# GpSimd takes a clip and an addition, and SP issues one of the stores

### What is the reference?

```python
def binarize(x): return jnp.where(x >= 0, 1.0, -1.0)
def bconv3x3(x, w): # 3x3, stride 1, padding 1, on binarize(x) and binarize(w)
...
def _L0_conv_ref(x, w1, w2, ...):
    x_act, x_idle = (x[:, :P], x[:, P:])
    residual = x_act
    out = bn(bconv3x3(x_act, w1, stride=1), bn1_gamma, bn1_beta, bn1_mean, bn1_var)
    out = hardtanh(out + residual)                      # clip to -1..1
    x_idle = x_idle + move0_bias[None, :, None, None]
    out = channel_shuffle(jnp.concatenate([out, x_idle], axis=1))
    x_act2, x_idle2 = (out[:, :P], out[:, P:])
    residual = x_act2
    out = bn(bconv3x3(x_act2, w2, stride=1), bn2_gamma, bn2_beta, bn2_mean, bn2_var)
    out = hardtanh(out + residual)
    x_idle2 = x_idle2 + move1_bias[None, :, None, None]
    return channel_shuffle(jnp.concatenate([out, x_idle2], axis=1))
```

### What was edited?

GpSimd clips the second result of images 0 to 29, in two halves, and adds to the pass channels. VectorE no longer does that clip for these images, ScalarE no longer does the addition. GpSimd's clips wait for the low sum of the first convolution of the step before, its pass addition for the second packing. ScalarE's last addition and the store of the image move to step c-4. SP issues the stores of the pass channels, and its loads of a step are reordered.

```diff
--- before.py
+++ after.py
...
@@ -222,6 +224,10 @@
                 sp.wait_ge(moved, image(it, c) + 1)
                 src = x[bass.ds(image(it, c), 1), P:P + HALF, :].rearrange("o i q -> (o i) q")
                 sp.dma_start(main[slot][1::2, :], src).then_inc(mix_in[slot], 16)
+
+            def store_pass(n, slot):
+                dst = out[bass.ds(n, 1), :, 3, :].rearrange("o i (h q) -> (o i) h q", h=2)
+                sp.dma_start(dst, pass_tile[slot][:, :]).then_inc(pass_out[slot], 16)
 
 
             first = x[0:1, 0:P, :].rearrange("o (a i) q -> (o i) a q", a=2)
@@ -241,6 +247,8 @@
                 leaving = image(it, c - 1)
                 if leaving is not None:
                     load_mix(it, c - 1)
+                if image(it, c + 1) is not None and not (peeled and c + 1 < PASS_SLOTS // 2):
+                    load_pass(it, c + 1, reused=not peeled or c + 1 >= PASS_SLOTS)
                 ahead = c + AHEAD_AT_START - 1 if peeled and c < MAIN_SLOTS - AHEAD else c + AHEAD
                 if image(it, ahead) is not None and not (peeled and c == 0) and not (peeled and c < MAIN_SLOTS - AHEAD and ahead >= MAIN_SLOTS):
                     if peeled and ahead == MAIN_SLOTS - 1:
@@ -248,8 +256,9 @@
                         sp.wait_ge(s_signs[0], 1)
                         sp.wait_ge(s_signs[1], 1)
                     load_act(it, ahead, reused=not peeled or ahead >= MAIN_SLOTS)
-                if image(it, c + 1) is not None and not (peeled and c + 1 < PASS_SLOTS // 2):
-                    load_pass(it, c + 1, reused=not peeled or c + 1 >= PASS_SLOTS)
+                if leaving is not None:
+                    sp.wait_ge(pass_added, leaving + 1)
+                    store_pass(leaving, pass_slot(it, c - 1)[0])
 
             for s in range(HIGH_SLOTS):
                 sp.wait_ge(high_out[s], 16 * (IMAGES // HIGH_SLOTS))
@@ -317,12 +326,12 @@
                 nc.vector.scalar_tensor_tensor(out=x_up, in0=bank_view(buffers(k, n)[0]), scalar=gain[:, k:k + 1], in1=x_up,
                                                op0=ALU.mult, op1=ALU.add).then_inc(up_summed[k], 1)
 
-            def clip(k, part, *sums):
+            def clip(k, part, *sums, signal=None):
                 for summed, n in sums:
 
                     dve.wait_ge(summed[k], n + 1)
                 nc.vector.tensor_scalar(part, part, high[:, k:k + 1], low[:, k:k + 1],
-                                        ALU.min, ALU.max).then_inc(clipped[k], 1)
+                                        ALU.min, ALU.max).then_inc(signal or clipped[k], 1)
 
 
             for k in (0, 1):
@@ -402,17 +411,15 @@
                     if in_halves(last):
 
                         sum_low(1, tile, last)
-                        clip(1, rows(tile, HROWS, HROWS), (low_summed, last))
+                        clip(1, rows(tile, HROWS, HROWS), (low_summed, last), signal=clipped_half)
                         sum_up(1, tile, last)
-                        clip(1, rows(tile, 0, HROWS), (up_summed, last))
+                        clip(1, rows(tile, 0, HROWS), (up_summed, last), signal=clipped_half)
                         continue
 
                     sum_up(1, tile, last)
                     sum_low(1, tile, last)
                 if ahead is not None:
                     scale_lower(ahead)
-                if last is not None:
-                    clip(1, tile[:, :], (low_summed, last), (up_summed, last))
                 if ahead is not None:
                     pack(0, ahead)
                 if now is not None:
@@ -524,10 +531,6 @@
                 dst = out[bass.ds(n, 1), :, 1, :].rearrange("o i q -> (o i) q")
                 act_engine.dma_start(dst, high_tile[slot][1::2, :]).then_inc(high_out[slot], 16)
 
-            def store_pass(n, slot):
-                dst = out[bass.ds(n, 1), :, 3, :].rearrange("o i (h q) -> (o i) h q", h=2)
-                act_engine.dma_start(dst, pass_tile[slot][:, :]).then_inc(pass_out[slot], 16)
-
 
             act_engine.wait_ge(s_chain, 1)
             act_engine.wait_ge(s_first, 16)
@@ -553,31 +556,33 @@
                 if leaving is not None:
                     act_engine.wait_ge(moved, leaving + 1)
                     store_high(leaving, high_slot(it, c - 1)[0])
-                    slot, turn = pass_slot(it, c - 1)
-                    act_engine.wait_ge(pass_in[slot], turn * 16 + 16)
-                    nc.scalar.activation(pass_tile[slot][:, :], pass_tile[slot][:, :], ACT.Identity,
-                                         bias=pass_add).then_inc(pass_added, 1)
-                if last is not None:
+                done = image(it, c - 4)
+                if done is not None and not in_halves(done):
+                    act_engine.wait_ge(clipped_low, done + 1)
+                    act_engine.wait_ge(clipped[1], done + 1)
+                    tile = main[main_slot(it, c - 4)[0]]
+                    nc.scalar.activation(tile[:, :], tile[:, :], ACT.Identity,
+                                         bias=clip_bias[:, 1:2]).then_inc(out_final, 1)
+                if in_halves(last):
+                    if last == IMAGES - 2:
+
+                        act_engine.wait_ge(out_final, ended(done))
+                        store_out(done, main_slot(it, c - 4)[0], 0, SIDE)
                     tile = main[main_slot(it, c - 3)[0]]
-                    parts = (rows(tile, HROWS, HROWS), rows(tile, 0, HROWS)) if in_halves(last) else (tile[:, :],)
-                    for part, done in enumerate(parts):
+                    for part, half in enumerate((rows(tile, HROWS, HROWS), rows(tile, 0, HROWS))):
                         if part == 1 and is_last(before):
 
                             round_low(1, before, reused=True)
-                        act_engine.wait_ge(clipped[1], ended(last, part))
-                        nc.scalar.activation(done, done, ACT.Identity,
+                        act_engine.wait_ge(clipped_half, ended(last, part) - (IMAGES - 2))
+                        nc.scalar.activation(half, half, ACT.Identity,
                                              bias=clip_bias[:, 1:2]).then_inc(out_final, 1)
-                        if in_halves(last):
-                            act_engine.wait_ge(out_final, ended(last, part))
-                            store_out(last, main_slot(it, c - 3)[0], (1 - part) * HROWS, HROWS)
+                        act_engine.wait_ge(out_final, ended(last, part))
+                        store_out(last, main_slot(it, c - 3)[0], (1 - part) * HROWS, HROWS)
                 if before is not None and not is_last(before):
                     round_low(1, before, reused=last is not None)
-                if leaving is not None:
-                    act_engine.wait_ge(pass_added, leaving + 1)
-                    store_pass(leaving, pass_slot(it, c - 1)[0])
-                if last is not None and not in_halves(last):
-                    act_engine.wait_ge(out_final, ended(last))
-                    store_out(last, main_slot(it, c - 3)[0], 0, SIDE)
+                if done is not None and not in_halves(done) and not in_halves(last):
+                    act_engine.wait_ge(out_final, ended(done))
+                    store_out(done, main_slot(it, c - 4)[0], 0, SIDE)
 
         @block.gpsimd
         def _(pool):
@@ -593,6 +598,30 @@
                 half = lanes[:, a * HALF:(a + 1) * HALF]
                 nc.gpsimd.affine_select(out=half, in_=half, compare_op=ALU.not_equal, fill=1.0,
                                         base=-a, pattern=[[-2, HALF]], channel_multiplier=1).then_inc(s_lanes, 1)
+
+            def clip_half(part, summed, n):
+                pool.wait_ge(summed[1], n + 1)
+                return nc.gpsimd.tensor_scalar(part, part, high[:, 1:2], low[:, 1:2], ALU.min, ALU.max)
+
+            pool.wait_ge(s_params, 1)
+            for c in range(1, IMAGES + 2):
+                n = c - 4
+                if 0 <= n < IMAGES - 2:
+                    tile = main[n % MAIN_SLOTS]
+                    if c <= IMAGES:
+
+                        pool.wait_ge(low_summed[0], c)
+                    clip_half(rows(tile, HROWS, HROWS), low_summed, n).then_inc(clipped_low, 1)
+                    clip_half(rows(tile, 0, HROWS), up_summed, n).then_inc(clipped[1], 1)
+                n = c - 1
+                if n < IMAGES:
+                    slot = n % PASS_SLOTS
+                    pool.wait_ge(pass_in[slot], n // PASS_SLOTS * 16 + 16)
+                    if c >= 2:
+
+                        pool.wait_ge(packed_ready[1], c - 1)
+                    nc.gpsimd.tensor_scalar(pass_tile[slot][:, :], pass_tile[slot][:, :], pass_add, None,
+                                            ALU.add).then_inc(pass_added, 1)
 
 
 def kernel(x, L0_conv_w1, L0_conv_w2, L0_conv_bn1_gamma, L0_conv_bn1_beta, L0_conv_bn1_mean, L0_conv_bn1_var,
```

(2 more changed lines are left out.)

### Where does the old version spend its time?

The page is one execution under the profiler, slowest core; times in us unless marked ns, Lnnn a source line. Parts: engine busy times, 40 slices in busy tenths (PEclk is TensorE's granted clock), DMA queues, the critical chain, the costliest instruction groups (busy, mean ns, idle before and its releaser), DMA issues. The chain is left out here.

```text
span 529.5 us, 6991 instructions
## 1 busy us (share of the span) xinstructions
PE 457.8 (86%) x2616; PEld 253.9 (48%) x2616; DVE 495.2 (94%) x390; ACT 423.9 (80%) x227; POOL 1.3 (0%) x9
## 2 busy tenths in 40 slices
PE   4997988898888888988888899888888988888680
PEld 2454544455545454545444555454544554444340
DVE  5657999999999999999999999999999999999974
ACT  2564989888888898888889988888898888886644
POOL 0000000000000000000000000000000000000000
PEclk9899999999999999999999999999999999999886
DMA  8999888999999999999999999999999999988774
GB/s 308 430 370 340 326 328 315 409 419 421 416 424 432 420 427 413 424 427 413 423 427 426 427 404 413 429 421 415 427 427 424 423 407 433 423 315 315 279 322 182
DMA packets 24424, 206.81 MB, mean 391 GB/s; under 512 B 3296, under 2 KB 3296, under 8 KB 12512
## 3 DMA queue, kind: packets, MB, share of 16 engines
q1 hardware_dynamic: 12352, 103.95, 49.7%
q10 hardware_dynamic: 12064, 102.77, 45.9%
HBM read 103.95 MB, written 102.76 MB: 390 GB/s over the span
## 5 line engine op out<-in xcount | busy, mean ns | idle before, releaser
L433 PE MATMUL conv<-packed,signs 128*128 128x392 f16 x2304 | 413.7, 335 | 54.3 <-DVE main L317 41.9
L433 PEld LDWEIGHTS conv<-packed,signs 128*128 128x128 f16 x2304 | 223.6, 98 | 234.0 <-issue 66.2
L568 ACT ACTIVATE main<-main,t 128x3136 f32<-128x3136 f32 (+1 forms) x34 | 93.7, 2755 | 60.1 <-DVE main L324 60.1
L317 DVE SCALAR_TENSOR_TENSOR main<-conv,t,main 128x1568 f32<-128x1568 f32 x64 | 118.1, 1846 | 7.0 <-PE conv L443 7.0
L324 DVE TENSOR_SCALAR main<-main,t 128x3136 f32<-128x3136 f32 (+1 forms) x66 | 122.7, 1859 | 0.3
L309 DVE SCALAR_TENSOR_TENSOR main<-low_conv,t,main 128x1568 f32<-128x1568 f16 x64 | 118.0, 1843 | 1.9 <-ACT low_conv L503 1.9
L503 ACT ACTIVATE low_conv<-conv 128x1568 f16<-128x1568 f32 x64 | 93.8, 1466 | 16.6 <-PE conv L433 12.4
L549 ACT ACTIVATE high<-main,t 128x3136 f32<-128x3136 f32 x32 | 92.7, 2897 | 12.3 <-DVE main L324 12.3
L302 DVE TENSOR_TENSOR packed<-upper,lower 128x1680 f16<-128x1680 f16 x64 | 66.0, 1031 | 8.1 <-PE conv L433 4.5
L513 ACT ACTIVATE upper<-main,t 128x1624 f16<-128x1624 f32 x31 | 51.1, 1648 | 7.4 <-DMA main<-x 5.4
L443 PE MATMUL conv<-low_conv,unpack 128*128 128x392 f16 x256 | 52.8, 328 | 3.7 <-ACT low_conv L503 3.7
(11 more groups left out here) (39 smaller groups left out, 9.7 us busy)
## 6 DMA issues: line engine op xcount, KB each, us to landing
main<-x SPq DMA_DIRECT2D x31, 1568.0 KB, 12.5
out<-main ACTq DMA_DIRECT2D x30, 1568.0 KB, 12.2
pass<-x SPq DMA_DIRECT2D x32, 784.0 KB, 15.3
main<-x SPq DMA_DIRECT2D x32, 784.0 KB, 8.0
out<-high ACTq DMA_DIRECT2D x32, 784.0 KB, 9.3
out<-pass ACTq DMA_DIRECT2D x32, 784.0 KB, 8.2
out<-main ACTq DMA_DIRECT2D x4, 784.0 KB, 3.3
main<-w SPq DMA_DIRECT2D x2, 576.0 KB, 8.4
```

The lines of the kernel that those rows point to most:

```text
L317: nc.vector.scalar_tensor_tensor(out=x_up, in0=bank_view(buffers(k, n)[0]), scalar=gain[:, k:k + 1], in1=x_up, op0=ALU.mult, op1=ALU.add). ...
L433: ins = nc.tensor.matmul(conv[b][:, chunk * BANK:chunk * BANK + CHUNK], signs[k][:, tap * P:(tap + 1) * P], window[:, :, 0:SIDE], start=(t ...
L568: nc.scalar.activation(done, done, ACT.Identity, bias=clip_bias[:, 1:2]).then_inc(out_final, 1)
```

### What were the times without the change?

| | before |
|---|---|
| time, median of 3 runs | 531.12 us (531.12 to 534.17) |
| the profiled execution: its time | 531.57 us |
| its span | 529.5 us |
| VectorE (DVE) busy | 495.2 us, 94% |
| TensorE (PE) busy | 457.8 us, 86% |
| ScalarE (ACT) busy | 423.9 us, 80% |
| GpSimd (POOL) busy | 1.3 us |
| DMA | 206.81 MB, 390 GB/s over the span |

### Faster or slower?

Slower: a run takes 15.7% more time than it did.

| | before | after |
|---|---|---|
| time, median | 531.13 us | 615.64 us (611.85 to 617.82) |
| ratio, 95% interval | | 1.157 (1.149 to 1.165) |
| span of the profiled execution | 529.5 us | 610.0 us |
| VectorE busy | 495.2 us | 570.4 us |
| ScalarE busy | 423.9 us | 370.4 us |

A forecast was written before the change was run, and what follows sets the result against it. VectorE and full DMA engines were taken as the bound. 13.5 us of VectorE work plus one 2.1 us hold gave 15.6, taken as 16.0 against 15.34 us: 0.65 us over 29 images, 19 us, so 550 us, range 521 to 585.

The forecast's parts named there:

- VectorE is the limit, and gains by the clip are capped by the DMA engines: From 93 to 460 us: VectorE busy 364.45 of 367.00 us, DMA share 1.01; only start and tail gain, 0 to 8 us.
- The two engines exclude each other at double rate: VectorE's takes and clips, 0.61 to 0.65 ns per element, and GpSimd instructions block each other, estimated 2.1 us per GpSimd instruction.
- the rule that the prediction had assumed: VectorE instructions at double rate, 0.61 to 0.65 ns per element, share GpSimd's way to memory; sums at 1.18 ns don't.
- The addition falls beside the up sum and costs little: GpSimd's pass addition, estimated at 2.1 us, runs beside VectorE's up sum, which reads PSUM, and hardly delays VectorE.
- A net loss of 0.65 us per image: VectorE's spacing per image in the loop goes from 15.34 us to an assumed 16.0 us; 19 us over 29 images.
- The prediction's own price for two holds, 17.7 us: VectorE's spacing per image if both GpSimd clips hold it up, beside the take, the first clip and the take.
- 1.9 us per image saved on VectorE: Taking one 128x3136 clip of 1.91 us per image from VectorE lowers its own cadence to about 13.5 us.

The follow-up runs named there:

- both parts put back: Against the changed kernel, VectorE clips the second result and ScalarE adds to the pass channels again, GpSimd does nothing in the loop: 536.74 us.

### Why was the prediction right in direction and too small?

**The main cause.** While GpSimd works on SBUF tiles, those VectorE instructions stand still that take two inputs from SBUF, or that run there at about 0.6 ns per element, double the rate of the others. In the changed kernel the lower take (signs out of `main`, one input, double rate) took 2.30 us instead of 1.06, the packing (two SBUF inputs) 2.31 instead of 1.03, one low sum (two SBUF inputs, 1.18 ns per element) 3.44 instead of 1.84: 4.12 us per image. With all the work back on VectorE and ScalarE and only the changed queue and store order left, the kernel took 536.7 us. With GpSimd running the same three instructions beside that, on tiles that nothing else touches, it took 653.3 us: 116.6 us for GpSimd's activity alone, 3.9 us for each of 30 images. The Trainium skill, SBUF — State Buffer, section "Who interferes with whom", says that such instructions of VectorE and GpSimd instructions that read SBUF lock each other out of a shared pair of ports; the trace agrees, and the up sum, which reads PSUM and one SBUF tile, kept 1.84 us beside a running GpSimd addition.

**The account.** The times add up in three steps. The new order of SP's queue and the later store cost 5.6 us (536.7 against 531.1). GpSimd's three instructions cost 116.6 us (653.3). Taking the second clip from VectorE, and letting GpSimd's instructions do the real work, gave back 37.7 us (615.6), 1.26 us per clip of 1.91 us. The sum is 84.5 us.

**VectorE is the limit, and gains by the clip are capped by the DMA engines.** Right. With both parts put back and the clip left out altogether the kernel took 537.1 us, the same as with it, while VectorE was idle 50 us of 367 at a DMA share of 1.01. The prediction allowed a gain of 0 to 8 us; it was 0.

**The two engines exclude each other at double rate.** Right in kind, and too narrow. The low sum, at 1.18 ns per element outside the rule that the prediction had assumed, was held up longest, 1.60 us. And the forecast took over from the Trainium skill that the second to start is blocked for the whole instruction of the first. By the records the hold is shorter: the addition's record ends at 313.19 us, the low sum's at 313.90, so the low sum's own 1.84 us began at 312.06 at the latest, 1.13 us before the addition's end.

**The addition falls beside the up sum and costs little.** Wrong. The up sum is 1.84 us, the addition 4.24 us, and it was estimated at 2.1 us from GpSimd selects of 64 and 128 elements. The rest held the low sum behind it up for 1.60 us. With this addition alone on GpSimd the kernel took 576.3 us, 39.5 us above both parts put back.

**A net loss of 0.65 us per image: 13.5 us of VectorE's work and one hold of 2.1 us, rounded up to a spacing of 16.0 us from image to image.** This is the step that failed most. Both clips held VectorE, for 1.24 and 1.28 us, so the clips alone cost 2.52 us, and the addition 1.60 us; none of the three was hidden, where the forecast counted little more than one clip and no addition. The spacing became 18.14 us. The prediction's own price for two holds, 17.7 us, comes near that by luck: it has each clip's hold too long and leaves the addition's out.

**1.9 us per image saved on VectorE.** Too much. The clip had lain between two up sums, where VectorE waits for TensorE to finish 16 matmuls and `take_off` (four more matmuls), 3.76 us. Without the clip VectorE ran into that wait: with only the clips on GpSimd it waited 30.3 us there in all, against 7.0 us before, and the kernel took 584.5 us. Most of that wait hung on TensorE's clock: it was 0.24 to 0.38 us in some images and 1.64 to 1.87 us in others, where the 16 matmuls took about 4.3 us instead of 2.9.

**TensorE's clock.** The prediction had nothing for it. In the changed kernel TensorE's waits for the up sum came to 90.6 us, the longest 4.0 us, against 41.9 and 1.8 us before. Behind an idle time of 3.88 us, 16 matmuls took 5.30 us (331 ns each, the level of 1.2 GHz) where 16 at full clock take 2.91 us (182 ns), and the mean granted clock from 93 to 460 us was 0.92 instead of 1.00. In the changed kernel VectorE waited 13.4 us in all for the up sum's input; an estimate of what the clock cost there is at most that. No run holds the clock fixed, so its exact part stays open.

### What carries over to other kernels?

Before an elementwise instruction goes to GpSimd, list what VectorE runs at that moment. Here the sum out of PSUM, with one SBUF input and at single rate, kept its time beside a GpSimd addition, while two-input and double-rate instructions were held up. Take GpSimd's duration for that very operation and size from a run, not from another operation on a twelfth of the elements or fewer. And look at what the freed time would have waited for: where the DMA engines are full, as here before the change, an instruction taken from the busiest engine can be worth nothing even if it costs nothing elsewhere.

### What did the runs show that I had not expected?

- GpSimd's durations go by the operation. The pass addition took 4.24 us for 1568 float32 elements, in nearly every image alike; with a maximum as second operation it took 5.55 us, 1.31 us more.
- GpSimd is held up too. With its instructions on tiles of their own, its first addition was recorded 0.04 us behind a packing of VectorE and took 5.11 us, against 4.23 us later. A clip that began while VectorE was idle took 1.65 us; with VectorE at its takes and clip, the first clip of an image was recorded at up to 4.05 us. That fits the upper take and the clip of VectorE that kept their time beside the first clip's record: a GpSimd record can begin before GpSimd holds anything.
- A clip (minimum and maximum) keeps VectorE out for much less than an addition: the lower take ended at 306.38, and the packing, 1.03 us long and ended at 308.78, can have started at 307.75, so the second clip held it for about 1.37 us at most. The Trainium skill, GPSIMD Engine Reference, section "Elementwise — side-by-side cycle accounting", has 1.03 cycles per element at 1.2 GHz for bodies of up to two operations; an estimate by it is 1.35 us, which fits the clip and not the addition. Why the addition is slower stays open.
